# The lag between two interleaved streams of a decoder kernel: 48 units of the plan instead of 9

## What was changed

One constant is changed. It sets how far stream 1 stands behind stream 0 in the order of every engine, and nothing else: the instructions of each stream, their buffers and their waits stay.

```diff
 TIMELINE = timeline()
-LAG = 9
+LAG = 48
```

## The computation

```python
x = _layernorm(x + _L0_attn_ref(x, ...))                 # causal linear attention, 16 heads of 8
x = _layernorm(x + _L0_xattn_ref(x, ctx_1024, ...))      # cross attention over 154 keys
x = _layernorm(x + _L0_ffn_ref(x, ...))                  # soft mixture: 512 slots, GELU MLP
x = _layernorm(x + _L1_attn_ref(x, ...))                 # exp-feature attention, not causal
x = _layernorm(x + _L1_xattn_ref(x, ctx_1024, ...))      # cross attention over 154 keys, with a mask
x = _layernorm(x + _L1_ffn_ref(x, ...))                  # top 2 of 4 experts, each an encoder layer:
...
            scores = jnp.einsum('bhqd,bhkd->bhqk', q, k) / scale
            attn = jax.nn.softmax(scores, axis=-1)
            o = jnp.einsum('bhqk,bhkd->bhqd', attn, v).transpose(0, 2, 1, 3).reshape(b, s, d)
            o = o @ ow.T + ob
            x = _layernorm(x + o, n1w, n1b)
            ff = jax.nn.relu(x @ l1w.T + l1b) @ l2w.T + l2b
            return _layernorm(x + ff, n2w, n2b)
```

## Where the time went without the edit

| what | value |
|---|---|
| median of 3 runs | 1650.08 us (1649.34 to 1650.71) |
| span of the profiled execution | 1640.2 us |
| busy: TensorE matmul | 1349.0 us (82%) |
| busy: TensorE weight load | 590.3 us (36%) |
| busy: VectorE | 953.0 us (58%) |
| busy: ScalarE | 800.4 us (49%) |
| busy: GpSimd | 85.7 us (5%) |

### Its profile

How to read it: one execution, slowest core, us unless ns; L and a number is a source line. 1 busy time by engine, 2 the same in 40 slices (tenths; PEclk the granted TensorE clock), 3 DMA queues, 4 the chain that set the end, 5 groups by cost and what they waited for, 6 DMA issues and landing times. The chain is left out here.

```text
span 1640.2 us, 19847 instructions
## 1 busy us (share of the span) xinstructions
PE 1349.0 (82%) x7204; PEld 590.3 (36%) x7204; DVE 953.0 (58%) x2544; ACT 800.4 (49%) x1598; POOL 85.7 (5%) x81
## 2 busy tenths in 40 slices
PE   5687778988986899789948877798798789977995
PEld 4433323645323223422333332364542322242223
DVE  2376833246516883788458674514562588469846
ACT  0185532323333676458617654133243358745872
POOL 0001000001000000100010000000100100020002
PEclk9999998998997899989978989799899789988998
DMA  6100000000002000100010000000000200010000
GB/s 143 32 1 1 1 1 0 1 1 0 1 0 71 0 1 1 52 0 1 1 43 5 1 1 1 0 1 1 1 1 1 71 0 1 1 52 0 1 1 13
DMA packets 14224, 20.83 MB, mean 13 GB/s; under 512 B 3817, under 2 KB 10477, under 8 KB 13849
## 3 DMA queue, kind: packets, MB, share of 16 engines
q1 hardware_dynamic: 14121, 19.49, 4.4%
HBM read 18.41 MB, written 1.05 MB: 12 GB/s over the span
## 5 line engine op out<-in xcount | busy, mean ns | idle before, releaser
L1060 ACT ACTIVATE pt<-psum 128x512 f32<-128x512 f32 x672 | 365.3, 606 | 252.1 <-PE psum L726 153.1
L1213 DVE TENSOR_REDUCE neg_max<-psum 128x1 f32<-128x512 f32 x512 | 324.7, 686 | 60.6 <-PE psum L692 57.9
L726 PE MATMUL psum<-q_st,k_st 104*128 104x512 f16 (+4 forms) x896 | 289.9, 369 | 13.8 <-ACT pt L1058 4.3
L760 PE MATMUL psum<-pt,v 128*32 128x512 f32 (+3 forms) x2048 | 252.1, 566 | 6.7 <-DVE pt L1241 5.7
L692 PE MATMUL psum<-k_st,q_st 96*128 96x512 f16 x512 | 200.6, 419 | 25.3 <-ACT q_st L1040 14.4
L726 PEld LDWEIGHTS psum<-q_st,k_st 104*128 104x128 f16 (+2 forms) x896 | 81.7, 98 | 183.6 <-DVE neg_max L1213 62.3
L1217 DVE TENSOR_REDUCE neg_max<-psum 128x2 f32<-128x320 f32 x256 | 113.2, 487 | 46.4 <-PE psum L701 34.2
L1044 ACT ACTIVATE k_st<-psum,colmask 96x160 f16<-96x160 f32 (+1 forms) x256 | 116.2, 535 | 43.3 <-PE psum L682 42.8
L598 POOL TENSOR_TENSOR rstd<-var,half 128x4 f32<-128x4 f32 x44 | 45.5, 1034 | 1383.6 <-DVE var L1290 1383.6
L692 PEld LDWEIGHTS psum<-k_st,q_st 96*128 96x128 f16 x512 | 51.2, 102 | 136.6 <-ACT pt L1060 34.1
L1058 ACT COPY pt<-psum 128x512 f32<-128x512 f32 (+3 forms) x256 | 91.5, 504 | 12.5 <-PE psum L726 12.5
(11 more groups left out here) (216 smaller groups left out, 1801.1 us busy)
## 6 DMA issues: line engine op xcount, KB each, us to landing
ew<-in_ew SPq DMA_DIRECT2D x8, 578.0 KB, 3.7
er<-in_er SPq DMA_DIRECT2D x8, 448.0 KB, 4.5
ew<-in_ew SPq DMA_DIRECT2D x8, 193.0 KB, 2.5
x_T<-in_x_T SPq DMA_DIRECT2D x4, 256.0 KB, 3.1
x<-in_x SPq DMA_DIRECT2D x4, 256.0 KB, 3.7
out<-x SPq DMA_DIRECT2D x4, 256.0 KB, 2.3
w_a<-in_w_a SPq DMA_DIRECT2D x1, 768.0 KB
rows<-in_rows SPq DMA_DIRECT2D x1, 576.0 KB
```

The lines of the kernel that those rows point to most:

```text
L726: last = mm(out[:, lo:S], w.k_st[0:K, G, g, kt * P:(kt + 1) * P], w.q_st[0:K, G, lo:S], start=True, stop=a.kind != "cross_full")
L760: last = mm(w.p[32 * g:32 * g + 32, 3, lo:S], w.v[k0:k1, kt, c:c + 32], w.pt[k0:k1, u % 2, 0 if rest else g, lo:S], start=kt == 0, stop=kt ...
L1060: actv(w.pt[:, u % 2, g, :], bank, ACT.Exp).then_inc(w.weighted, 1)
L1213: V.tensor_reduce(w.neg_max[:, G, qt, g:g + 1], w.bank[a.bank_of("max", n)][:, 0:a.nk], AX.X, ALU.max, negate=True).then_inc(w.reduced, 1)
```

## On the chip

The kernel now needs 8.2% more time.

| | before | lag 48 |
|---|---|---|
| median | 1650.39 us (4 runs) | 1787.6 us (4 runs, 1775.22 to 1787.99) |
| ratio to before | | 1.0818, 95% interval 1.0775 to 1.086 |
| span of the profiled execution | 1640.2 us | 1786.0 us |
| TensorE busy / idle in the span | 1349.0 / 291.2 us | 1420.8 / 365.2 us |
| mean granted TensorE clock | 0.920 | 0.896 |

The account below looks back on a forecast made before the run. Bound by TensorE in paired groups, VectorE in paired heads, latency in norms and MLP; 70 us won less 20 us for the ends, net 50 off 1650, gives 1600 us, range 1545 to 1665.

Parts of the forecast that it names:

- What bounds each stage: Side by side at lag 9: two attention groups bound by TensorE, two expert heads by VectorE, norms and MLP by latency.
- The step that failed: Between setup and ends: a third of TensorE's about 210 idle us, 70 us, is filled or returns as higher clock.
- A head beside a group: In the experts: 23.3 us of VectorE for both, with TensorE at 7.5 us for head maxima and about 10 for group.
- The ends: Both iterations: one stream alone for 39 units more at each end, costing 10 us per iteration, 20 in all.
- The way to the other side: Norms' latency holds groups, middle gives only 20 us, ends cost 20 us per iteration: 1670 us; slower given 0.25.

## Looking back

### Why the prediction was wrong

The forecast was 1600 us, faster by 50; the kernel became slower, 1650.4 to 1787.6 us (ratio 1.0818). The main cause: like stages side by side overlapped better than the unlike stages that the shift put in their place. Measured by what the work of each stream takes with the other one out of the way, 1 us with both streams at work did 1.37 us of such work at a lag of 9 and 1.26 us at 48 (below, the ratio of a pair of stages is this figure for the time that the pair takes). With 1.37 kept, the kernel would by estimate have lost only the 28 us of its longer ends.

The loss lies in both parts of the plan: with the lag at 48 only up to the experts the kernel lost 58 us, with the lag at 48 only in the experts 91 us. Of the 91 us, 44 hang on one pair: at a lag of 9 the two streams' latency chains, the experts' norms and MLP, ran through at the same time and cost hardly more than one stream's. With norms and MLP left out of the experts, the same shift cost 47 us. In step each stream went from the first to the second norm of an expert in 18.6 and 15.7 us, where one stream alone on the chip needs 17.8 us; at lag 48 it took 22.9 and 22.3 us, and the group beside the norms took 35.9 us instead of 23.5 in step and 18.2 alone. Leaving norms and MLP out at a lag of 9 saved 100 us, 25 us for each of the four stages of two streams, where one stream alone takes some 25 us for one.

Point by point:

- What bounds each stage was read rightly: two groups (scores, exp and weighting of four heads) side by side are bound by TensorE (19.69 of 20 us), two heads (an expert's projections and first row maxima) by VectorE (17.52 of 20), the norms by latency.
- The step that failed: of TensorE's 210 idle us in the middle, a third, 70 us, would be filled or come back as a higher clock. TensorE became idle for 74.0 us more and, at a mean clock of 0.896 instead of 0.920, busy for 71.8 us more. The idle time of a stage was taken for room. For two norms in step it was not: measured against each stream alone, 48.5 us of such pairs did the work of 105 us (ratio 2.16), where 138 us of groups beside norms did that of 188 (ratio 1.36). The prediction priced only what the new pairs would win and not what the old pairs had been saving.
- A head beside a group was put at 23.3 us of VectorE with TensorE in its shadow. The stretch in which stream 0's group stood beside stream 1's head took 27.0 us (761 to 788 us), with VectorE busy for 20.7 and TensorE for 23.2 of them. The estimate of 10 us of TensorE for one group rested on a misread row: the 31 ScalarE instructions in 20 us were taken for exp tiles, and only 23 were. Two groups side by side take 28.5 us, nearly all of it TensorE's, so one needs some 14 us, and 14 + 7.5 us is no longer well in the shadow of 23.3. Overall a head beside a group did less than like beside like: a ratio of 1.27, against 1.43 of two heads and 1.33 of two groups.
- The ends were put at 20 us. One stream stood alone for 144.5 us in all instead of 40.5. At the ratio of the kernel before, these 104 us of work would have taken 104 / 1.37 = 76 us, so they cost an estimated 28 us. The size was nearly right; it is a fifth of the loss. In the first iteration stream 1's last norm came 39.4 us after stream 0's instead of 8.1 us.
- The way to the other side was named: norms that hold the groups to their pace. Its price, 20 us for the middle still on the winning side, was wrong in sign: with the lag at 48 in the experts alone, ends included, the kernel lost 91 us.
- The front part was not thought of apart. With the lag at 48 only up to the experts the kernel lost 58 us, and 46.5 us of its longer span was longer TensorE busy time for the same matmuls. With the feature attention beside the mixture, and then the second cross attention beside the feature attention, the granted clock was 0.57 and 0.59 in windows of 20 us in which TensorE was busy for 20.00 and 19.06 us; the second of these pairs did hardly more than one stream at a time (ratio 1.06). Both windows hold some of the feature attention's 32 matmuls that read only 16 rows (L963). The 32 took 19.1 us in all with both streams in step, 31.9 us at lag 48 and 25.7 us with one stream after the other, a median of 0.64, 1.06 and 1.05 us each. So that stage drew the low clock without a partner as well, was largely spared it when in step, and at lag 48 the other stream's matmuls ran through the low stretch with it.

How the group beside a norm is stalled is seen in the trace, not isolated by a run: a norm's four VectorE steps (3.35 us) stand ahead of the group's maxima, TensorE waits 2.65 us for the bank they hold, then the other stream's projections hold TensorE for 3.4 us and VectorE waits 5.43 us. Doubling the units between a norm's steps, which also moved what stands beside what, gave back 15 of 137 us, which its interval hardly tells from nothing. How the other half of the experts' loss (47 us without norms) divides between heads, ends and clock stays open. So does how the 58 us of the front part divide between its new pairs, the longer time alone and the clock, and what in the order of the matmuls set the clock there.

### What to carry to other kernels

Before two interleaved streams are shifted against each other, time each stage alone and in its present pair: idle time in a stage of short dependent steps can already be doing double duty, because two latency chains in step cost about what one does (17.8 us alone, 18.6 and 15.7 us in step; 25 us saved where both streams' chains were left out, as long as one of them takes alone). The stage to set beside a latency chain is then another latency chain, and a pair of a chain and a throughput stage has to beat the two old pairs together, not the old chain's idle time. A stream's throughput stage can be such a chain as well: a group alone took 18.2 us, two side by side 28.5 us. Its maxima and scores pass through three PSUM banks in turn, and the number of banks is the likely reason; no run varied it.

### What the runs showed of the hardware

The granted clock depends on how the same work is paired. The clock records hold only the levels 0.5 and 1.0 (1.2 and 2.4 GHz); the same 7204 matmuls took 1349.0 us of busy time at a mean clock of 0.920, 1420.8 us at 0.896 and 1582.7 us at 0.822 with one stream after the other. Of these, 198.2, 311.4 and 538.4 us fell on the low level. By windows the order is less simple: with the shift the clock was 0.57 from 340 to 360 us, where TensorE counted as busy for all 20.00 us, and 0.91 from 741 to 761 us, where it was busy for 12.77. Matmuls at the low clock take longer and so count as busier. The Trainium skill, "TensorE: Matmul & The Clock Gate", section "Part 1: The HAM clock gate", says that the throttled state is the default and that activity releases it; over three whole runs the traces agree in direction (82%, 80% and 72% of the span busy, clock 0.920, 0.896 and 0.822), but with the lag at 48 only up to the experts it was 82% and 0.902, and with the lag at 48 only in them 80% and 0.905.

The Trainium skill, "Perfetto Trace Analysis", section "Optimization Strategy", says that a kernel whose most contended engine changes over time may be improved by interleaving those regimes. Here the measurement goes the other way: the shift that set unlike stages beside each other lost 137 us as a whole, and in it VectorE-bound heads beside TensorE-bound groups did 1.27 times the work of one stream alone, less than the 1.43 of two heads and the 1.33 of two groups at a lag of 9.
